# Zeros only behind each expert's last row, scatters awaited two tiles later, late weights on ACT's queue, the last units in else-branches

**Trace summary.** The page is one execution under the profiler, slowest core; times in us unless marked ns, Lnnn a source line. Parts: engine busy times, 40 slices in busy tenths (PEclk is TensorE's granted clock), DMA queues, the critical chain, the costliest instruction groups (busy, mean ns, idle before and its releaser), DMA issues.

```text
span 351.7 us, 5169 instructions
## 1 busy us (share of the span) xinstructions
PE 287.8 (82%) x1713; PEld 238.4 (68%) x1714; DVE 223.6 (64%) x483; ACT 143.9 (41%) x221; POOL 151.5 (43%) x165
## 2 busy tenths in 40 slices
PE   0899999929859999289999999999999999924600
PEld 0444444329759998168888999999999999924500
DVE  4879999743748877117979475975974793023623
ACT  1984783307532551082463728238233343300300
POOL 3501547774767675000000077740057770376061
PEclk9999999969969999769999999999999999975855
DMA  8999993278277722943232345752369951695252
GB/s 251 386 419 445 397 417 137 89 209 328 77 236 242 257 104 76 320 143 105 78 105 89 85 141 167 211 148 91 90 195 317 333 165 39 231 326 188 74 159 76
DMA packets 40177, 69.87 MB, mean 199 GB/s; under 512 B 5657, under 2 KB 30234, under 8 KB 40016
## 3 DMA queue, kind: packets, MB, share of 16 engines
q1 hardware_dynamic: 30656, 45.36, 37.2%
q0 software_dynamic: 6528, 17.01, 15.0%
q10 hardware_dynamic: 2960, 7.10, 5.8%
HBM read 41.96 MB, written 28.31 MB: 200 GB/s over the span
## 4 chain that ended last, share of the span: by engine, by line
PE 47%; DMA 26%; POOL 12%; issue 10%; SPq 2%; POOLq 0%; DVE 0%; ACT 0%; DVEq 0%; ACTq 0%
PE ps L692 44%; DMA x_rows<-wgu,place 14%; POOL x_rows L477 11%; DMA x_rows<-rT 8%; PE ps L787 3%; DMA y_rows<-arena 3%; POOL kv L490 2%; DMA kv<-y_rows,place 1%; SPq L321 1%; SPq L346 0%; POOLq L53 0%; SPq L350 0%; SPq L338 0%; DVE late L1223 0%; ACT arena L630 0%
## 5 line engine op out<-in xcount | busy, mean ns | idle before, releaser
L692 PE MATMUL ps<-arena,wgu 128*128 128x128 f32 (+1 forms) x1024 | 138.3, 294 | 11.2 <-issue 11.2
L692 PEld LDWEIGHTS ps<-arena,wgu 128*128 128x128 f32 x1024 | 130.6, 198 | 14.6 <-issue 11.6
L490 POOL DMA_INDIRECT kv<-y_rows,place x64 | 64.3, 1004 | 130.8 <-DMA y_rows<-arena 98.1
L477 POOL DMA_INDIRECT x_rows<-wgu,place x64 | 70.6, 1103 | 52.1 <-DMA x_rows<-wgu,place 18.5
L1102 DVE TENSOR_TENSOR arena<-arena,ps 128x512 f32<-128x512 f32 x36 | 24.8, 688 | 91.3 <-ACT arena L625 44.8
L692 PE MATMUL ps<-wdn,arena 128*128 128x256 f32 (+1 forms) x288 | 69.8, 387 | 8.1 <-ACT arena L630 8.1
L692 PEld LDWEIGHTS ps<-wdn,arena 128*128 128x128 f32 x288 | 53.7, 194 | 14.9 <-issue 8.5
L630 ACT COPY arena<-ps 128x512 f32<-128x512 f32 x34 | 19.9, 586 | 88.8 <-PE ps L692 73.0
L692 PE MATMUL ps<-arena 128*128 128x512 f32 x96 | 43.0, 599 | 0.0
L625 ACT ACTIVATE arena<-ps 128x512 f32<-128x512 f32 x36 | 21.5, 598 | 44.7 <-PE ps L692 44.6
L787 PE MATMUL ps<-ident,arena 128*128 128x128 f32 x144 | 23.1, 286 | 13.2 <-DMA arena<-x_rows 13.2
(11 more groups left out here) (151 smaller groups left out, 264.6 us busy)
## 6 DMA issues: line engine op xcount, KB each, us to landing
y_rows<-arena SPq DMA_DIRECT2D x72, 128.0 KB, 1.8
x_rows<-rT SPq DMA_DIRECT2D x1, 8192.0 KB, 29.5
wgu<-wgu_in SPq DMA_DIRECT2D x4, 2048.0 KB, 22.1
arena<-x_rows SPq DMA_DIRECT2D x64, 128.0 KB, 2.8
wgu<-wgu_in ACTq DMA_DIRECT2D x12, 512.0 KB, 5.3
wdn<-wd_in SPq DMA_DIRECT2D x1, 4096.0 KB, 40.5
wgu<-x_in SPq DMA_DIRECT2D x4, 512.0 KB, 6.2
arena<-x_in SPq DMA_DIRECT2D x8, 256.0 KB, 4.7
```

The lines of the kernel that those rows point to most:

```text
L477: pool.indirect_dma_start(out=x_rows, in_=x_sb[:, t, :], in_offset=None, out_offset=bass.IndirectOffsetOnAxis(ap=place[:, t, s:s + 1], axi ...
L490: pool.indirect_dma_start(out=y4[:, k, at_n:at_n + D].bitcast(i32), out_offset=None, in_=y_bits, in_offset=bass.IndirectOffsetOnAxis(ap=pl ...
L692: ins = nc.tensor.matmul(dst, lhsT(c), rhs(c), start=(c == 0), stop=(c == C - 1))
```

**Old kernel.**

- median of 3 runs: 355.59 us
- the profiled execution, its span: 353.78 us, 351.7 us
- PE busy: 287.8 us, 82% of the span
- DVE, ACT, POOL busy: 223.6, 143.9, 151.5 us
- chain that ended last, by engine: PE 47%, DMA 26%, POOL 12%, issue 10%
- granted TensorE clock, mean: 0.92 of full speed
- HBM read, written: 41.96 MB, 28.31 MB

**Reference program.**

```python
x = hidden                                    # (4, 512, 256), f32
xn = layernorm(x)
# RWKV time mix
xk, xv, xr = (xn * mix + shifted(xn) * (1 - mix) for each of three mixes)
k, v, r = xk @ Wk.T, xv @ Wv.T, sigmoid(xr @ Wr.T)
s = (r * wkv_scan(decay, first, k, v)) @ Wo.T  # a recurrence over the 512 steps
# experts: 16, the best 4 of each row
probs = softmax(xn @ w_router.T)
top_w, top_e = top_k(probs, 4); top_w /= sum(abs(top_w))
for e in range(16):
    coeff = sum(where(top_e == e, top_w, 0))
    h = silu(xn @ w_gate[e]) * (xn @ w_up[e])
    ffn += coeff * (h @ w_down[e])
return x + s * silu(ffn)
```

**Change tried.** Four things. SP no longer stores zeros over 8 MB; once the counts are known it stores one tile of zeros behind the last row of each expert, and zeros for the four tiles past all experts. These stores come after the first weights in SP's queue, and the first load of x tiles waits for them. The tiles beyond level 3 are then loaded by SP with plain transfers instead of GpSimd's gathers. GpSimd waits for a tile's scatters two tiles later instead of one. The weights of experts 8 to 15 are issued by ACT, one expert at a time, at units 2 to 5 and 8 to 11, with the wait for all scatters at unit 8 on ACT; SP has that wait at unit 16. PE and ACT read the number of units ahead of unit 30, and finish the last two units in the else-branch of each optional block, with constants in place of the registers that were read behind the blocks.

```diff
+            for k in range(2): 
+                sp.dma_start(wgu[:, ee]..., wgu_in[ee]...).then_inc(wgu_in_s[k], 16)
             sp.wait_ge(zeros_ready, 1)
-            sp.dma_start(static_v, zeros.unsqueeze(1).to_broadcast([P, E, LEVELS * D])).then_inc(zeros_stored, 16)
+            sp.dma_start(x_rows[IDLE_ROW:].rearrange("(p t) d -> p t d", p=P), zeros[:, :].unsqueeze(1).to_broadcast([P, IDLE, D])
+                         ).then_inc(zeros_stored, 16)
+            sp.wait_ge(ends_known, 1)
+            for e in range(E):
+                end = sp.value_load(row_end[0:1, e:e + 1], min_val=0, max_val=E * PLACE - P)
+                sp.dma_start(x_rows[bass.ds(end, P), :], zeros[:, :]).then_inc(zeros_stored, 16)
...
+            def load_more(i):
+                wait(sp, xt_psum, i - XG + 1)
+                for j in range(2):
+                    n = LEAVING + 2 * (i - NEED) + j
+                    row = tile_row(slice(n, n + 1))
+                    sp.dma_start(xg[i % XG][:, j, :], x_rows[bass.ds(row, P), :]).then_inc(xg_in[i % XG], 16)
...
                 if level == 0:
+                    sp.wait_ge(zeros_stored, 16 * (E + 1))
                     sp.wait_ge(mix_ready, 2 * 3)
...
-                    load_weights(2)
...
             for i in range(XG, NEED):
-                if i == E * 3 // 4 - 1:
+                if i == E:
                     sp.wait_ge(tiles_out, T)
-                    load_weights(3)
                 load(i)
...
-            pool.wait_ge(zeros_stored, 16)
             def tile_stored(t):
-                pool.wait_ge(x_out[t % 2], 16 * TOPK * (t // 2 + 1))
+                pool.wait_ge(x_out[t % 4], 16 * TOPK * (t // 4 + 1))
                 pool.sem_inc(tiles_out, 1)
...
-                    if s == TOPK // 2 - 1 and t > 0:
-                        tile_stored(t - 1)
+                    if s == TOPK // 2 - 1 and t > 1:
+                        tile_stored(t - 2)
+            tile_stored(T - 2)
             tile_stored(T - 1)
...
+            def load_expert(e):
+                act.dma_start(wgu[:, e]..., wgu_in[e]).then_inc(wgu_in_s[2 + e - E // 2], 16)
...
-                        if w == 2 and n < 3 * C:
-                            act.wait_ge(zeros_stored, 16)
...
+                if i == 2:                          # ACT, unit i
+                    act.wait_ge(more_known, 1)
+                if i == E // 2:
+                    act.wait_ge(tiles_out, T)
+                if 2 <= i < 2 + LEVELS:
+                    load_expert(E // 2 + i - 2)
+                elif E // 2 <= i < E // 2 + LEVELS:
+                    load_expert(i + LEVELS)
...
+            def drain(units):                       # PE; ACT has the like
+                end(units - 1)
+                gate_up_more(units - 1)
+                for n in range(2):
+                    down_last(n, units - 2 + n, n, down_weights(units - 2 + n))
+            def optional_from(units):
+                if units == NP:
+                    drain(units)
+                    return
+                with pe.If(blocks > units // 2):
+                    end(units - 1)
+                    begin(units)
+                    end(units)
+                    begin(units + 1)
+                    optional_from(units + 2)
+                with pe.Else():
+                    drain(units)
...
-            blocks, low = units_used(pe)
-            optional(pe, blocks, step)
-            at_more = pe.value_load(used[0:1, 2:3], min_val=2 * (FIRST - 2 - NEED), max_val=2 * (NP - 2 - NEED))
-            ww = [chosen(at_more + a) for a in range(4)]
-            loads = pe.value_load(used[0:1, 7:8], min_val=32, max_val=32 * (NP - NEED) // 4)
-            other = pe.value_load(used[0:1, 8:9], min_val=0, max_val=1)
-            with pe.If(other > 0):
-                pe.wait_ge(more_loaded[(FIRST - 1) % 4], loads)
-                gate_up(low + LAG - 1, (FIRST - 1) % 2, more_spaces(FIRST - 1))
-            with pe.Else():
-                ...
+                if i == NEED - 2:
+                    pe.wait_ge(more_known, 1)
+                    pe.wait_ge(slots_known, 1)
+                    blocks, _ = units_used(pe)
...
+            V.tensor_scalar(row_end[:, :], base[BATCH][0:1], -1.0, None, ALU.add).then_inc(ends_known, 1)   # DVE, in levels_due
...
             places_of(3)
+            levels_due()
             mixed(1, 2)
-            levels_due()
```

More of the change, by code:

```diff
@@ L25 @@
 BLOCKS = (NP - FIRST) // 2
-PLACE = TOK
+PLACE = TOK + P
+IDLE = LEVELS
+IDLE_ROW = E * PLACE + LEVELS * P
 ODD = 2 * E * PLACE
@@ L40, in rwkv_times_moe @@
     X = mybir.AxisListType.X
-    places = E * PLACE + (LEVELS + MORE) * P
+    places = IDLE_ROW + IDLE * P
     x_rows = nc.dram_tensor("x_rows", [places, D], f32, kind="Internal").ap()
@@ L48, in rwkv_times_moe @@
     out_v = out_order(out)
-    x_bits, y_bits = x_rows.bitcast(i32), y_rows.bitcast(i32)
-    static_v = x_rows[0:E * PLACE].rearrange("(e q p j) d -> p e q (j d)", e=E, p=P, j=LEVELS)[:, :, 0, :]
+    y_bits = y_rows.bitcast(i32)
     ctx = ExitStack()
@@ L71, in rwkv_times_moe @@
         place = sb("place", [P, T, TOPK], i32)
-        more_idx = sb("more_idx", [P, MORE], i32)
+        row_end = sb("row_end", [1, E], i32)
+        zeros = sb("zeros", [P, D])
         more_expert = sb("more_expert", [1, MORE], i32)
@@ L111, in rwkv_times_moe @@
         x_sb = wgu[:, E - LEVELS:E].rearrange("p e c n -> p (e c n)").rearrange("p (t n) -> p t n", n=D)
-        zeros = rT[:, 0, 0:LEVELS * D]
         LATE = RINGS * 2 * D
@@ L144, in rwkv_times_moe @@
         tiles_due, due_f = scratch(2, E), scratch(2)
-        totals = scratch(E + 1)
+        totals = scratch(E)
         ntilei, ntr = (scratch(E).bitcast(i32) for _ in range(2))
@@ L148, in rwkv_times_moe @@
         before, ones = (scratch(P // 2).bitcast(f16) for _ in range(2))
[L149 to L153, removed]
+        by_expert = scratch(2, E)
+        spill_end, spill = (by_expert[:, n, :] for n in range(2))
+        on_diag, of_expert = scratch(2, E)[0:E], scratch(2)[0:E]
+        ended = scratch(2 * MORE // 2).bitcast(f16)[0:E, :].rearrange("e (q n) -> e q n", q=2)
+        iota_more, row_base, skipped = (scratch(MORE) for _ in range(3))
         leaving_rows = scratch(LEAVING)
@@ L177, in rwkv_times_moe @@
         prefix = [ps[:, COUNT_BANK[b], 0:(TB + 1) * E].rearrange("p (t e) -> p t e", t=TB + 1) for b in range(BATCH)]
-        more_ps = ps[:, B_R, 0:3 * MORE].rearrange("p (q n) -> p q n", q=3)
+        more_ps = ps[0:1, B_R, 0:2 * MORE].rearrange("p (q n) -> p q n", q=2)
         x_in_s = [sem(f"x_in{b}") for b in range(BATCH)]
         route_in, proj_in, wo_in = sem("route_in"), sem("proj_in"), sem("wo_in")
-        wgu_in_s, wdn_in = [sem(f"wgu_in{i}") for i in range(E // LEVELS)], sem("wdn_in")
+        wgu_in_s, wdn_in = [sem(f"wgu_in{i}") for i in range(2 + E // 2)], sem("wdn_in")
         more_loaded = [sem(f"more_loaded{i}") for i in range(4)]
-        zeros_ready, zeros_stored = sem("zeros_ready"), sem("zeros_stored")
+        zeros_ready, zeros_stored, ends_known = sem("zeros_ready"), sem("zeros_stored"), sem("ends_known")
         consts = sem("consts")
-        N_CONSTS = 14
+        N_CONSTS = 13
         var_ready, rstd_ready, nbias_ready = sem("var_ready"), sem("rstd_ready"), sem("nbias_ready")
@@ L198, in rwkv_times_moe @@
         place_ready, due_known = sem("place_ready"), sem("due_known")
-        x_out = [sem(f"x_out{i}") for i in range(2)]
+        x_out = [sem(f"x_out{i}") for i in range(4)]
         tiles_out = sem("tiles_out")
@@ L204, in rwkv_times_moe @@
         xg_in = [sem(f"xg_in{i}") for i in range(XG)]
-        xg_more = [sem(f"xg_more{i}") for i in range(XG)]
         y_out = [sem(f"y_out{i}") for i in range(2)]
@@ L389, in _ @@
                         load_x(m)
+            load_more(NEED)
             store_y(NEED - LAG)
@@ L392, in _ @@
             load_x(RINGS)
+            load_more(NEED + 1)
             store_y(NEED - LAG + 1)
             def step(i):
+                load_more(i)
                 for j in range(2):
                     n = 2 * (i - FIRST) + j
-                    store_more(y_ready, i - LAG + 1, i % 2, j, leaving_row(slice(n, n + 1)))
+                    store_more(y_ready, i - LAG + 1, i % 2, j, tile_row(slice(n, n + 1)))
             blocks, low = units_used(sp)
@@ L404, in _ @@
                 for j in range(2):
-                    row = leaving_row(bass.ds(first + (2 * n + j), 1))
+                    row = tile_row(bass.ds(first + (2 * n + j), 1))
                     if n < LAG - 2:
@@ L502, in load_rows @@
                         load_slot(q, j, 2 * (m % GROUPS) + j, k, y_in[q])
[L504 to L511, removed]
             rows_ready(32 * (E // 2))
@@ L518, in _ @@
             load_rows(4)
-            pool.wait_ge(more_known, 1)
-            for i in range(NEED, FIRST):
-                gather(i)
             pool.wait_ge(slots_known, 1)
```

(129 more changed lines are left out.)

16 lines of the change are left out of this document (5 added, 11 removed).

**After the run.** Change in run time: -8.8%.

The changed kernel takes 324.04 us (median of 4 runs, 322.8 to 324.88), against 355.22 us for the kernel before beside it: ratio 0.9122, 95% interval 0.9081 to 0.9163. The profiled executions took 353.78 and 324.38 us, their spans are 351.7 and 322.6 us, and the 29.1 us between the spans are what the traces can explain. All medians are of fast runs: one run with the one-tile lag put back (337.89 us) and one with both the lag and the store put back (1680.54 us) were slow and are left out.

The account below looks back on a forecast made before the run. Matmuls bound PE without a gap from 151 to 310 us; gains come from its idle stretches elsewhere, mostly due to scatters. 355.6 - 18 - 5 = 332.6 us; predicted 332.5 us, range 324 to 342.

Parts of the forecast that it names:

- The scatters held up PE, so their end sets the front: PE's waits: 13.2 us for x tiles and 8.1 us behind ACT's eviction go back to the scatters, which run to 136.9 us.
- They begin 6 us sooner without the store: Start of the scatters: without the 29.5 us store of 8 MB of zeros they begin at 27 us instead of 33.3.
- With two tiles in flight GpSimd does not wait for landings: GpSimd's scatters: it no longer stands still for each tile, about 5.1 us a tile, estimated, against 6.5.
- The pace is 5.1 us a tile, and the last scatter lands near 113 us: GpSimd's scatters: 64 issues of 0.97 us with some 0.3 us between; last landing near 113 us instead of 140.
- ACT's wait for all scatters at unit 8 costs little: ACT's new wait: unit 8 comes at about 116 us, after the last scatter's landing near 113, so little cost.
- 18 us of the front are saved: PE's idle time in waits for x tiles (13.2 us) and behind ACT's eviction (8.1 us): 18 us of it counted as saved.
- The tail gives 5 us, since seven register loads move ahead and the jump stays: End of the kernel: of eleven idle microseconds of PE with a jump and seven register loads, 5 us saved.
- The strongest way to a slower kernel: Zeros land after the first scatters, ACT stands at unit 8, else-branches cost a second jump: together 361 us; slower given 0.03.

**Why the prediction was right in direction and 8.5 us too high.**

The forecast was 332.5 us, with 324 to 342 as its range; the kernel takes 324.04. It lies inside the range by 0.04 us, with single runs of 322.8 and 323.71 below it, so that the range held is luck. **The main cause of the gain is that the scatters end sooner: with the 8 MB store and the one-tile lag both put back into the changed kernel, the last scatter starts at 138.1 us instead of 119.7 and the kernel takes 346.06 us, 22.0 us more.** Of the 21.9 us gained up to the last transposition (the front; what follows it is the tail), 20.6 come back in that run.

- *The scatters held up PE, so their end sets the front.* Right. Over the runs the last transposition starts later when the last scatter does: at 282.6 us for a last scatter at 119.7 (the changed kernel), at 286.3 for 124.0 (the store put back), at 289.4 for 124.6 (the one-tile lag put back), at 303.2 for 138.1 (both). The end is not all of it: the runs at 124.0 and 124.6 are 3.1 us apart. The waits show where: with the lag put back PE started its units sooner (first transposition at 71.9 us against 73.3) and stood 5.1 us behind ACT, which waited for all scatters; with the store put back it stood 1.2 us there and 2.9 us for x tiles.
- *They begin 6 us sooner without the store.* They begin at 29.2 us, 4.1 us sooner, right behind the first places, which this execution wrote at 28.7 us and the one before at 26.8. That difference is mostly spread: the old kernel with the two-tile lag alone wrote them at 27.9, and in three other kernels without the store the scatters begin at 27.8 to 28.2 us. With the store put back alone the kernel took 329.05 us.
- *With two tiles in flight GpSimd does not wait for landings.* Right: 18.5 us of such waits became 2.7. In the kernel before, this alone brought 342.19 us from 354.42; undone alone in the changed kernel, it costs 7.9 us (331.98). The two parts are not additive, and the reason shows in the waits: with one tile of lag GpSimd waits 8.5 us for landings without the store and 16.9 with it; with two tiles of lag and the same store it waits 0.9 us. That landings are slower with the store because the weights behind it then flow while the scatters are under way is my reading, and no run isolates it.
- *The pace is 5.1 us a tile, and the last scatter lands near 113 us.* Missed by 10 us, 2 of them by the later start: the 64 issues took 73.0 us, 1.14 us each on average and not the median of 0.97, so the pace is (119.7 - 29.2) / 63 x 4 = 5.7 us, and the last tile was reported at 122.8. It did no harm, for the reason of the next point.
- *ACT's wait for all scatters at unit 8 costs little.* Right here, though not because it is short. ACT stood 5.9 us there, and PE, with products of the next units still to do, was busy for 33.67 of the 34 us from 95 to 129. The margin is small: with the one-tile lag put back the last tile was reported at 127.0 us instead of 122.8, ACT stood 11.1 us, and PE 5.1 us behind it.

ACT in the changed kernel around that wait, from the timeline (start us, us, line and operation, and in brackets the idle time ahead of it):

```profile
122.86 0.33 ACTq L552 DMA_DIRECT2D wgu<-wgu_in  x1
123.30 0.58 ACT L624 COPY arena<-ps 128x512 f32<-128x512 f32 x1 [5.90 <-POOLq L478]
```

- *18 us of the front are saved.* This is the step that was too small: it summed idle time, and the front gained 21.9 us. From the start to the last transposition PE was idle for 304.5 - 272.5 = 32.0 us before and for 282.6 - 269.5 = 13.1 after: 18.9 us of idle time, about as counted. But PE was also busy for 3.0 us less with the same work, which I had left out. Two kernels with the same front and another tail have 17.8 and 17.9 us less of idle time and 5.5 and 5.0 us less of busy time than before. Between the first transposition and the last, where the waits were, the busy time of the changed kernel is 5.7 us less.

PE between the first and the last transposition, before and after (start and end, us, then busy us and instructions of PE, PEld, DVE, ACT and POOL, the granted clock, the DMA share and GB/s):

```profile
76.90:304.50 227.60, 213.45 (x1431) 198.32 (x1432) 146.23 (x227) 95.55 (x139) 93.36 (x89) 0.95 0.52 167
```

```profile
72.90:282.60 209.70, 207.78 (x1432) 193.63 (x1431) 149.72 (x234) 95.67 (x140) 79.30 (x77) 1.00 0.57 179
```

The waits before were followed by matmuls at the lower clock: the granted clock, where 1.00 is the upper of its two levels of 2.4 and 1.2 GHz, was 0.71 from 70 to 79 us, 0.84 from 79 to 106 and 0.72 from 141 to 151 before; it is 1.00 in all of that work now. With the one-tile lag put back, eight products took 3.75 us right behind the stop of 5.1 us and 1.89 us ahead of it. The Trainium skill ("TensorE: Matmul & The Clock Gate", Part 1) says that an idle PE falls to half rate and returns to full rate only once it has been busy again; the trace agrees, with 0.72 in the stretch where PE stood for 8.1 us and 1.00 where it did not stop.

- *The late weights move to ACT's queue.* I gave this no term of its own, and no run moves the weights alone. With the scatters late, it and all the rest of the change in the front are worth 1.3 us, which the spread can hide. With the scatters early, the old kernel with the two-tile lag has a front of 292.7 us, and the changed kernel with the store put back, its weights on ACT, one of 286.3; 4.5 of these 6.4 us lie in PE's wait behind ACT's eviction, which fell from 5.7 to 1.2. The cost that goes is that of a store of y of 128 KB, which lands 7.55 us after issue behind 2 MB of weights in the same queue and holds ACT's eviction. The Trainium skill ("DMA: Bandwidth & Descriptors", section "Queues, rings and completion order") says that a DMA engine takes up the descriptors of a ring in order; the trace agrees, with 7.55 us for that store against a median of 1.8.
- *The tail gives 5 us, since seven register loads move ahead and the jump stays.* The size was 7.2 us and the reason fell. Five register loads put back into PE's last branch left the kernel at 324.31 us, with 4.8 us of idle PE there instead of 3.5, and a kernel without these loads had 4.3. PE's whole old tail put back (branches, a jump past the unused ones, loads, a second branch) made a stop of 8.5 us and 327.29 us. So most of what PE's else-branch saves, 4.2 us by the spans and 3.3 by the times, lies in what else the old tail has: the jump past the unused branches, the second branch and two further loads. I take it to be the jump, as entering the one else-branch costs a stop of 3.16 us, but no run puts back a jump alone. The Trainium skill ("Runtime: NRT & Kernel Launch", section "Instruction fetch mechanics") says that a taken branch to code outside the window held on the chip waits for a fetch of that code; the 3.16 us at such a branch fit, and no run here tells this from another cost of branching. The other 3.0 us of the tail lie with the rest of the change there, such as the count read ahead and ACT's tail, and were not told apart.
- *The strongest way to a slower kernel,* the small stores of zeros landing too late: it did not happen. The first transposition starts at 72.9 us, 4.0 us sooner than before, and PE has no wait for x tiles left. ACT did stand at unit 8, and the else-branch did cost a stop, at the prices above.

The forecast subtracted 23 us where the spans differ by 29.1, from two missed sizes, the front (3.9, of it 3.0 of matmul time and 0.9 of idle time) and the tail (2.2). The remaining 2 us or so are that it took differences of the profiled executions from the median of 355.59, and the profiled execution before ran at 353.78.

**What to carry to other kernels.**

Where a chain of small transfers feeds the engine that bounds the kernel, wait for each only when its value or its buffer is needed: letting two tiles be in flight, at the price of two semaphores, brought 12 us of 354 in the kernel before. Price an idle stretch of PE with the slower matmuls that follow it, not with the idle time alone. And see what stands behind a wait in its queue: with bulk weights ahead of a small store on the critical loop PE stood for 5.7 us. The same wait for all scatters on ACT cost PE next to nothing while it lasted 5.9 us, and 5.1 us where it lasted 11.1.

**What the runs showed that I had not expected.**

- Around a stop of ACT of 5.9 us in the middle of the loop PE was idle for 0.33 us in 34, while a stop of 11.1 us at the same wait, with the one-tile lag put back, held PE for 5.1 us.
- Two causes that cost 6.8 and 3.7 us of the front singly cost 20.6 together. Undoing one at a time would have put their worth at half of what it is.
- Five register loads on PE left the time as it was, while at the jump into the else-branch PE stood for 2.1 to 3.5 us in the five kernels with that branch.
